# First pass of a two-pass adjacency kernel: y's tiles turned by transposes, its halves added by VectorE

**Profile.** How to read it: one execution, slowest core, us unless ns; L and a number is a source line. 1 busy time by engine, 2 the same in 40 slices (tenths; PEclk the granted TensorE clock), 3 DMA queues, 4 the chain that set the end, 5 groups by cost and what they waited for, 6 DMA issues and landing times.

```text
span 836.9 us, 16369 instructions
## 1 busy us (share of the span) xinstructions
PE 770.2 (92%) x6402; PEld 532.1 (64%) x6402; DVE 426.7 (51%) x491; ACT 207.5 (25%) x405; POOL 415.4 (50%) x642
## 2 busy tenths in 40 slices
PE   5988999999999999999999999979988897878875
PEld 4766777777777777777777776756655564555543
DVE  1333233323323332332333335787978888887883
ACT  1432223312322332232223222561111111111111
POOL 6865354354635435453543522643754746556432
PEclk9999999999999999999999999978999999999998
DMA  8999999999999999999999952557999999999980
GB/s 237 295 325 310 317 331 316 297 306 302 312 293 307 299 289 310 294 312 299 305 299 290 306 164 102 211 209 288 391 397 398 397 398 398 397 399 397 398 309 6
DMA packets 131542, 255.42 MB, mean 305 GB/s; under 512 B 49484, under 2 KB 49588, under 8 KB 131508
## 3 DMA queue, kind: packets, MB, share of 16 engines
q0 software_dynamic: 63680, 134.12, 49.2%
q1 hardware_dynamic: 67472, 120.78, 43.8%
q10 hardware_dynamic: 356, 0.05, 0.0%
HBM read 253.21 MB, written 1.31 MB: 304 GB/s over the span
## 4 chain that ended last, share of the span: by engine, by line
PE 64%; DMA 17%; DVE 9%; POOL 7%; issue 2%; ACT 1%; SPq 0%; POOLq 0%; DVEq 0%; ACTq 0%
PE ps L806 20%; PE ps L835 20%; DMA raw<-in_adj_dram 17%; PE ps L791 13%; PE ps L951 5%; DVE tt L697 5%; PE ps L817 2%; POOL raw L252 2%; POOL rstd L516 1%; PE ps L773 1%; POOL ovar L553 1%; PE ps L931 1%; ACT osq L473 1%; PE ps L762 1%; POOL oz L544 1%
## 5 line engine op out<-in xcount | busy, mean ns | idle before, releaser
L264 POOL DMA_DIRECT2D rawq<-in_adj_dram x320 | 226.5, 715 | 228.4 <-DVE VT L606 222.1
L697 DVE STREAM_TRANSPOSE tt<-raw 128x1280 f32<-128x1280 f32 x160 | 225.2, 1475 | 41.3 <-DMA raw<-in_adj_dram 36.2
L951 PE MATMUL ps<-tt,Zm 128*64 128x256 f32 x1600 | 199.4, 397 | 35.6 <-DVE tt L697 35.6
L806 PE MATMUL ps<-raw,E 128*64 128x256 f32 x1600 | 192.0, 385 | 0.5 <-DMA raw<-in_adj_dram 0.5
L395 ACT COPY AT<-ps 128x1024 f32<-128x1024 f32 x120 | 115.7, 1015 | 294.5 <-PE ps L835 286.8
L951 PEld LDWEIGHTS ps<-tt,Zm 128*64 128x64 f32 x1600 | 122.6, 142 | 100.2 <-issue 41.3
L806 PEld LDWEIGHTS ps<-raw,E 128*64 128x64 f32 x1600 | 114.7, 138 | 59.1 <-issue 3.1
L613 DVE TENSOR_TENSOR hT<-hT,ps 128x512 f32<-128x512 f32 x60 | 41.3, 688 | 182.0 <-PE ps L835 182.0
L791 PE MATMUL ps<-ident,raw 128*128 128x128 f32 x960 | 117.8, 276 | 2.8 <-DMA raw<-in_adj_dram 2.7
L791 PEld LDWEIGHTS ps<-ident,raw 128*128 128x128 f32 x960 | 103.9, 141 | 24.2 <-issue 20.8
L835 PE MATMUL ps<-AT,y 128*64 128x256 f32 x960 | 116.8, 385 | 0.0
(11 more groups left out here) (84 smaller groups left out, 390.7 us busy)
## 6 DMA issues: line engine op xcount, KB each, us to landing
raw<-in_adj_dram SPq DMA_DIRECT2D x100, 1024.0 KB, 7.8
raw<-in_adj_dram POOLq DMA_DIRECT2D x140, 640.0 KB, 13.2
rawq<-in_adj_dram POOLq DMA_DIRECT2D x320, 128.0 KB, 5.9
raw<-in_adj_dram SPq DMA_DIRECT2D x20, 640.0 KB
out_dram<-X SPq DMA_DIRECT2D x20, 64.0 KB, 7.6
X<-in_x_dram SPq DMA_DIRECT2D x1, 512.0 KB, 9.8
X<-in_x_dram SPq DMA_DIRECT2D x1, 384.0 KB, 8.0
X<-in_x_dram SPq DMA_DIRECT2D x1, 256.0 KB, 4.1
```

The source lines that it names most:

```text
L264: eng.dma_start(rawq[q * BLK:(q + 1) * BLK, slot, :, :], src).then_inc(rawq_in[slot], 16)
L697: dve.transpose(tt[:, v % TBUF, :, rows].rearrange("p j (b r) -> p j b r", r=BLK), blocks).then_inc(tt_made, 1)
L806: ins = pe.matmul(ps[half * D:(half + 1) * D, BANK_YT + c, 0:WC], E[:, i, :], raw[:, g % RAW, r + half, c * WC:(c + 1) * WC], start=(i < 2 ...
L951: ins = pe.matmul(acc(m)[half:half + D, :], Zm[:, k, :], tt[:, v % TBUF, i, :], start=(k < 2), stop=(k >= SETS - 2))
```

**Starting point.**

- time, median of 3 runs: 842.78 us (839.73 to 844.28)
- the profiled execution: time, span: 838.58 us, 836.9 us
- granted TensorE clock, mean: 0.975
- TensorE busy (matmul): 770.2 us, 92%
- VectorE / ScalarE / GpSimd busy: 51% / 25% / 50%
- DMA, mean over the span: 305 GB/s

**Reference program.**

```python
# L0: graph product with adj and its transpose, then two layernorms
e   = concat([p_u * (diag_u[:, None] * x[:2048] @ W_u) + x[:2048],
          p_i * (diag_i[:, None] * x[2048:] @ W_i) + x[2048:]])
y   = adj.T @ e
h   = adj @ y
x1  = layernorm(x + layernorm(h) * ln_gamma + ln_beta + x)
# L1: a second product with adj
XB  = x1 @ B.T
u   = tanh(concat([x1, t]) @ W1 + b1) @ W2 + b2
out = layernorm(x1 + u + adj @ XB - adj.sum(1, keepdims=True) * XB)
```

**Change tried.**

`turn_y` uses eight transposes against the identity instead of eight products with `add_halves` (two unit matrices on top of each other, which add the two partial sums while they turn). Each transpose leaves the two partial sums side by side, so the result fills two PSUM banks (4 and 5) and not one. The copy out of PSUM by ScalarE is replaced by a reduction on VectorE that adds the two. VectorE runs it after `add_h` of group 9 and ahead of that block's last `turn_vgroup`; for the first block it comes after the whole of block 0's turning.

```diff
-BANK_Y = BANK_T + 3
+BANK_Y = BANK_T + 2
...
-            def copy_y(J):
-
-                act.wait_ge(y_turned, J)
-                act.copy(y[:, :, :, :], ps[:, BANK_Y, :].rearrange("p (v k d) -> p v k d", v=2, d=D)).then_inc(y_ready, 1)
-
             def keep_tiles(J, peeled):
                 if not peeled:
                     copy_yT(J)
-                    copy_y(J)
...
             copy_yT(NB)
-            copy_y(NB)
...
+            def add_y(J):
+
+
+                dve.wait_ge(y_turned, J)
+                halves = ps[:, BANK_Y:BANK_Y + 2, :].rearrange("p v (k h d) -> p (v k) d h", h=2, d=D)
+                dve.tensor_reduce(y[:, :, :, :].rearrange("p v k d -> p (v k) d"), halves, AX.X, ALU.add).then_inc(y_ready, 1)
+
...
             turn_vgroup(0, NV - 1)
+            add_y(1)
             dve.wait_ge(hT_zeroed, 1)
             dve.wait_ge(h_added, H_FREE)
 
             def block_work(J):
                 for g in range(NG):
                     add_h(J, g)
+                    if g == NG - 1:
+                        add_y(J + 1)
                     for v in range(NV):
                         if TURN_AT[VGROUPS[v]] == g:
                             turn_vgroup(J, v)
...
                 for v in range(2):
                     pe.wait_ge(yT_copied, 3 * J + 2 * v - 2)
                     for k in range(CH):
-                        ins = pe.matmul(ps[:, BANK_Y, (v * CH + k) * D:(v * CH + k + 1) * D], yT[:, v, k * P:(k + 1) * P],
-                                        add_halves[:, :], start=True, stop=True)
+                        ins = pe.transpose(ps[:, BANK_Y + v, k * P:(k + 1) * P], yT[:, v, k * P:(k + 1) * P], ident[:, :])
                 ins.then_inc(y_turned, 1)
```

**Effect.** The edit saved 1.1% of the run time.

With the change the kernel takes 832.67 us (median of 4 runs, 831.47 to 834.26), against 843.38 us for the kernel before in the same comparison: a ratio of 0.9888 with a 95% interval of 0.9854 to 0.9921, so 1.1% faster, 7 to 12 us. The profiled executions have spans of 836.9 us before and 829.8 us after.

A forecast was written before the change was run, and what follows sets the result against it. TensorE was taken to set the time at the first pass's column-block borders. Eight borders at 0.97 us plus 0.3 us at the last, none at the first, save 8 us: 834.8 us, range 830.5 to 840.0 us.

The forecast's parts named there:

- Half the instructions, half the time: Turning y at each column-block border: eight transposes take half, 0.95 us instead of 1.93, saving about 0.97 us per border.
- The addition hidden behind `mm_y`: At inner borders, VectorE sums the halves in 1.2 to 1.65 us during mm_y's 1.88 us, so mm_h finds y ready.
- The way to a slower kernel: Reducing pairs costs VectorE about 3 ns per element, each mm_h waits 1.2 us: about 847 us; chance of slower 0.07.
- VectorE's next sum of h just fits: At a border, VectorE's own turn starts some 1.5 us later, and its next sum of h still just fits.
- The loads follow: In the first pass, loads can follow 2% faster, as the turns wait for them only 2.7 us in all.
- The last border: No mm_y covers the addition there, 0.6 us longer than ScalarE's 0.59 us copy: a gain of 0.3 us.
- The first border: VectorE turns a group before adding, 2.37 + 1.2 us against TensorE's 0.95 + 1.88 us, so the gain is lost.

**Why the prediction was right, and where it was off.**

The prediction was 834.8 us, from 8 us saved. The kernel took 832.67 us, 1.1% less than before (ratio 0.9888, 0.9854 to 0.9921). The main cause is the one that it named: TensorE sets the time at the border between two column blocks, and turning y there takes 8 instructions and 1.02 us where it took 16 and 1.93 us. Against 25 later runs of the kernel before (839.77 us), the change stands at 0.9915. Against the same runs, with the transposes alone, ScalarE still copying (one half only, the addition left out), the ratio was 0.9886; with the copy alone moved to VectorE and the products kept, 1.0026; with the transposes made twice, 0.9990.

- **Half the instructions, half the time.** A product in float32 was recorded as two instructions, a transpose as one, and both kinds of instruction add about 0.12 us. It held, a little small: 0.91 us saved at each inner border and not 0.97. The estimate divided a run of 16 transposes, 1.90 us, by two; the run of eight took 1.02 us. With the eight made twice the run took 1.90 us, so the second eight added 0.88 us, and 0.14 us of the first run did not go by the count. The moved columns did not set the time: four float32 products of 128 columns each, those that take the mean off h in the kernel before, are eight instructions as well and add 1.09 us at a granted clock of 1.00. So at 128 columns a product costs 0.27 us and a transpose 0.13 us, 2.1 times less. The Trainium skill, "TensorE: Matmul & The Clock Gate", section "Terms", says that the transpose mode is four times as fast for FP32; the time measured here does not show that factor, but the count of instructions. No run separates the cost of an instruction from that of loading its weights, as each of these has a weight load of its own.

- **The addition hidden behind `mm_y`.** `mm_y` is TensorE's next work, products for the following block, which need no y. VectorE was to be free when y is turned, to take 1.2 to 1.65 us, and to be done before TensorE needs y for `mm_h`, the products with y. It held: VectorE had waited 0.23 us, the reduce took 1.22 us, the low end, and no inner border waits. The way to a slower kernel, 3 ns per element, did not come: 1.22 us for 1024 elements are 1.2 ns each. A reduce over pairs cost the same as VectorE's turn of 1024 elements, which took 1.22 us too. The Trainium skill, "VectorE: DVE Perf Modes", section "The perf-mode tier table", lists a reduce in the basic mode (1x) in all its columns: bf16, float32 and PSUM. The trace agrees with one rate for reduces: 418 ns for one of 260 elements in groups of 65 and 1220 ns for this one of 1024 in pairs are 1.05 ns for each further element. The forecast that VectorE's next sum of h just fits held too: it starts 0.14 us after VectorE's own turns end. But the margin is thin: with the reduce made twice, the whole gain was gone (841.80 us, ratio 1.0018), as each inner border grew by 1.00 us. The single reduce leaves 0.36 us, if the 0.25 us that lay between the reduce's end and `mm_h` in that kernel are counted.

- **The loads follow.** It was taken that the loads can follow a faster pass, as TensorE waits for them only 2.7 us at its turns. It held: from 60 to 515 us, where the change acts, TensorE waits for no load, before or after. The 2.7 us, and 4.1 us after, lie in the first block, ahead of the first turn of y, and say nothing about it.

- **The last border.** Said: 0.3 us gained, as nothing covers the addition there; by its own terms, 0.97 us less 0.6, it is nearer 0.4. Shown, from the turn of y to `mm_h`: 2.61 us before, 2.34 us after, 0.27 us.

- **The first border: this step failed.** It said that the gain is lost there, because VectorE turns a group before it adds (2.37 + 1.2 us) and TensorE has only a turn and one `mm_y` to do meanwhile (0.95 + 1.88 us). By these terms TensorE would have waited 0.74 us, so that 0.23 of 0.97 us were left. The border became 0.97 us shorter (7.29 to 6.32 us). `mm_y` was taken from an inner border at 1.88 us; at this one it takes 3.24 us before and 3.07 us after, since the granted clock was at 0.56 and 0.60 there, behind a wait of about 2.2 us for VectorE's constants. And VectorE starts its own turn 0.5 us ahead of TensorE's, which the sum left out. The reduce ends at 68.63 us, `mm_y` only at 70.28 us. At the full clock TensorE would have been through at 65.69 + 1.02 + 1.88 = 68.59 us, almost together with the reduce: by this estimate a part of the gain would have stayed even then. How long this border takes varies with the clock: 5.56 us in an execution in which it did not fall, although the transposes were made twice there, and 8.78 us in one with the products kept, in which it fell earlier. Against an inner border (5.53 us before, 4.63 us after) the low clock made it about 1.7 us longer both times. Of the 0.97 us only 0.46 lie in the turn of y (1.99 to 1.53 us), as the low clock lay over other pieces after than before. That it came both times, for as long, and covered the late addition is luck.

The sum of the trace is 0.97 + 8 x 0.91 + 0.27 = 8.5 us, and the first pass between the same two events is 444.4 us before and 435.9 us after. The prediction said 8 us: the first border brought 1.0 us more than that and the inner ones 0.5 us less, so the near agreement of the totals is in part luck. Of the 8.5 us the profiled spans show 7.1 (836.9 to 829.8), as the kernel after took 1.3 us longer behind the first pass, which no run explains. The medians differ by 10.7 us against the four runs of the kernel before and by 7.1 us against the 25 later ones; what the 10.7 us have beyond 8.5 is within the interval, and no trace shows it.

**What to carry to other kernels.**

Where TensorE sets the time, count its instructions: here an addition that was folded into a float32 product cost twice the instructions of a transpose (1.93 us against 1.02), and it could go to the engine that takes the result out of PSUM. That engine has to be done before TensorE's work in between is, with the time from its end to TensorE's start counted: here 0.36 us were left, and 1.2 us more work on VectorE gave everything back. Read a border's durations at that border; behind a wait of 2.2 us a stretch ran here at half the clock.

**What the runs showed of the hardware.**

- A stop of TensorE costs more than the stop: behind a wait of 0.8 us for y, `mm_h` added 1.95 us to the chain and not 1.73, and 0.25 us lay between the end of VectorE's reduce and `mm_h`'s start (with the reduce made twice; 0.04 us at the last border).
- Behind about 2.2 us without work, and after TensorE had begun again, its granted clock fell to the lower level: 0.56 from 67.5 to 70.7 us in the kernel before, 0.60 from 67.1 to 70.2 us after. With the transposes made twice it did not fall at all behind the same wait (1.00; `mm_y` 1.88 us instead of 3.24).
- Eight instructions of float32 products add 1.09 us when each product moves 128 columns and 0.97 us when it moves 64; eight transposes of 128 columns add 1.02 us. A product is two instructions, a transpose one.
- VectorE's reduce over pairs that lie 64 elements apart in PSUM, 1024 elements into 512, took 1220 ns, as long as VectorE's turn of 1024 elements.
